# A graph-attention layer's node stage: the transposes of the first norm's rows are put one pipeline step earlier in TensorE's order

**Profile.** How to read it: one execution, slowest core, us unless ns; L and a number is a source line. 1 busy time by engine, 2 the same in 40 slices (tenths; PEclk the granted TensorE clock), 3 DMA queues, 4 the chain that set the end, 5 groups by cost and what they waited for, 6 DMA issues and landing times. The chain is left out here.

```text
span 2467.1 us, 40189 instructions
## 1 busy us (share of the span) xinstructions
PE 2170.3 (88%) x8124; PEld 1349.0 (55%) x8124; DVE 2152.7 (87%) x3763; ACT 1694.3 (69%) x6204; POOL 1412.6 (57%) x1339
## 2 busy tenths in 40 slices
PE   2999999959998899998999899899999459999995
PEld 1887888734444445444444444444444236666663
DVE  6999777769999999999999999999999348999996
ACT  1333333349999999999999999999999304555554
POOL 2101111077766777667777776667765317878875
PEclk9999999979999999999999999999999759999998
DMA  5545555489999999999999999999998324555552
GB/s 144 187 172 178 188 192 194 180 296 384 382 368 352 364 378 367 373 368 370 365 371 366 360 378 364 350 373 383 362 368 313 85 72 136 160 158 159 159 158 83
DMA packets 250755, 676.15 MB, mean 274 GB/s; under 512 B 37308, under 2 KB 67305, under 8 KB 250627
## 3 DMA queue, kind: packets, MB, share of 16 engines
q0 software_dynamic: 145488, 498.99, 54.7%
q1 hardware_dynamic: 105139, 175.98, 21.2%
HBM read 589.72 MB, written 111.37 MB: 284 GB/s over the span
## 5 line engine op out<-in xcount | busy, mean ns | idle before, releaser
L1035 ACT ACTIVATE wv<-kv,zm 128x64 f32<-128x64 f32 x5040 | 1225.2, 338 | 11.9
L994 POOL DMA_INDIRECT kv<-kv_rows,idx x840 | 885.5, 1054 | 370.3 <-issue 226.6
L1115 PE MATMUL twin<-wv,pick 128*128 128x512 f32 x1260 | 644.0, 620 | 89.0 <-ACT wv L1035 85.0
L1172 DVE TENSOR_TENSOR prod<-kv,twin 128x1024 f32<-128x1024 f32 x420 | 509.6, 1213 | 67.4 <-DMA kv<-kv_rows,idx 56.8
L1188 DVE TENSOR_REDUCE score<-prod 128x16 f32<-128x1024 f32 x420 | 508.7, 1211 | 10.9
L1085 PE MATMUL twin<-q_pair,expand 128*128 128x512 f32 x840 | 402.2, 479 | 31.7 <-DMA q_pair<-q_pairs,idx 24.7
L1115 PEld LDWEIGHTS twin<-wv,pick 128*128 128x128 f32 x1260 | 211.1, 189 | 310.6 <-ACT wv L1035 211.3
L1086 PE MATMUL twin<-q_pair,expand 128*128 128x512 f32 x840 | 334.2, 398 | 0.0
L564 POOL DMA_INDIRECT row_of<-starts_rows,tile_i x49 | 49.1, 1002 | 403.1 <-DVE tile_f L485 403.1
L1085 PEld LDWEIGHTS twin<-q_pair,expand 128*128 128x128 f32 x840 | 160.2, 191 | 143.5 <-issue 124.4
L1115 PE MATMUL twin<-wv_dve_tiles,pick 128*128 128x512 f32 x420 | 215.7, 596 | 0.0
(11 more groups left out here) (246 smaller groups left out, 3548.6 us busy)
## 6 DMA issues: line engine op xcount, KB each, us to landing
parts<-part_sb SPq DMA_DIRECT2D x105, 264.0 KB, 6.1
kv_rows<-kv_out SPq DMA_DIRECT2D x49, 512.0 KB, 2.6
q_pairs<-q_split SPq DMA_DIRECT2D x49, 512.0 KB, 3.8
key_b<-key_rows SPq DMA_DIRECT2D x105, 128.0 KB, 7.7
kv<-kv_rows,idx POOLq DMA_INDIRECT x840, 12.1
xt<-in_x_dram SPq DMA_DIRECT2D x49, 256.0 KB, 3.7
q_rows<-q_out SPq DMA_DIRECT2D x49, 256.0 KB
x_one<-in_x_dram SPq DMA_DIRECT2D x49, 256.0 KB, 2.7
```

What stands on the lines that cost most here:

```text
L994: g.indirect_dma_start(out=kv[a.slot][:, n, :], out_offset=None, in_=kv_rows[:, :], in_offset=bass.IndirectOffsetOnAxis(ap=idx[a.slot][:, ...
L1035: last = act.activation(wv[n][:, cols], kv[b.slot][:, n, DM + h * DK:DM + (h + 1) * DK], ACT.Copy, scale=zm[b.slot][:, n, h:h + 1])
L1115: pe.matmul(SUMS[b.half][:, :], pick[b.half][:, n, :], wv[n][:, :], start=n == 0, stop=n == GT - 1).then_inc(sums_done, 1)
L1172: v.tensor_tensor(out=prod[q % 2][:, :].rearrange("p (t d) -> p t d", t=2), in0=kv[c.slot][:, 2 * q:2 * q + 2, 0:DM], in1=EXPANDED[q % 2][ ...
```

**Timings so far.**

| | value |
|---|---|
| median of three runs | 2466.95 us |
| the profiled execution | 2468.85 us, span 2467.1 us |
| granted TensorE clock, mean of the span | 0.967 |
| granted clock from 2060 to 2440 us | 1.00 |
| PE busy in 2140 to 2240 us | 95.58 us, 492 products |
| DVE busy in the same stretch | 92.43 us |
| POOL busy in the same stretch | 80.14 us |
| ACT busy in the same stretch | 55.45 us |

**Computes.**

```python
a = segment_sum(attn[:, :, None] * v[src], dst)      # edge stage, then per node:
o = a.reshape(n, 512) @ Wo
x1 = layernorm(h + o, ln1_g, ln1_b)
f = relu(x1 @ W1 + b1) @ W2 + b2                     # 512 -> 256 -> 512
y = layernorm(x1 + f, ln2_g, ln2_b)
out = layernorm(h + y)                               # no scale, no shift
```

**Change tried.** The four transposes of x1, with their two waits, leave the head of TensorE's step, where they served tile s - FEED, and go between the attention projection and the second layer, where they serve tile s - NORM1, the next one. Each tile's x1 is so turned one step ahead of its first layer. No other engine's list is touched, and no operation is added or removed.

```diff
                     def step(s, k):
                         tf, qf = s - FEED, (k - FEED) % 2
                         ta, qa = s - ATTEND, (k - ATTEND) % 2
-                        if on(tf):
-                            pe.wait_ge(x1_ready, tf + 1)
-                            if from_tile(tf, 1):
-                                pe.wait_ge(x1T_ready, tf)
-                            turn(x1[(k - FEED) % 4], X1_T, x1_turned)
                         if on(ta):
                             pe.wait_ge(attn_ready, ta + 1)
...
                                     last = pe.matmul(O_SUM[:, :], a[qa][:, c, :], w[:, c, :], start=n == 0 and c == 0,
                                                      stop=n == 2 and c == 3)
                             last.then_inc(o_done, 1)
+                        tn = s - NORM1
+                        if on(tn):
+                            pe.wait_ge(x1_ready, tn + 1)
+                            if from_tile(tn, 1):
+                                pe.wait_ge(x1T_ready, tn)
+                            turn(x1[(k - NORM1) % 4], X1_T, x1_turned)
                         if on(tf):
                             pe.wait_ge(hT_ready, 2 * tf + 2)
```

**Predicted.** TensorE bounds the node stage before the change, VectorE after it, near 8.1 us a step. Saving 0.24 us a step over some 47 full steps gives 11 us, so 2456 us, range 2450 to 2463.

**Outcome.** Faster: a run takes 0.55% less time than it did.

The kernel takes 2451.49 us (median of six runs, 2450.24 to 2453.51) against 2466.7 us (six runs, 2462.05 to 2468.29): the ratio is 0.9945, with a 95% interval of 0.9933 to 0.9957. It is 15.2 us faster; the forecast, 2456 us, had been made for a gain of 11 us.

A forecast was written before the change was run, and what follows sets the result against it.

The forecast's parts named there:

- The new bound: Node stage: VectorE becomes the bound near 8.1 us a step, its own step 8.13 us or some 0.08 less.
- TensorE's free step: Node stage: with the hole closed, a TensorE step of 8.33 us could fall to its busy time, 7.97 us.
- The hole: TensorE ahead of the first layer, waiting for ScalarE's copy of turned x1: 0.37 us a step, should close.
- The 11 us: Node stage gain: 0.24 us a step over some 47 full steps; TensorE's hole in full would be 17 us.
- The way to the other side: GpSimd gives x1 later, turn stalls between projection and second layer: 0.3 us a step, 2480 us; slower by over 0.2%: 0.04.
- 2.4 us to spare: Turn's new place after the projection: GpSimd's product ends at 2281.22, the projection at 2283.63.

**Why the prediction was right, and which terms were off.**

**The main cause.** The kernel went from 2466.7 to 2451.49 us, as forecast in direction and within the range of 2450 to 2463. TensorE set the pace of the node stage, and its first layer stood still in every step for ScalarE's copy of the turned x1. Turning x1 one step earlier, between projection and second layer, lets ScalarE make that copy while TensorE does the second layer; the first layer's wait fell from 10.7 us to 0.0 in 240 us, and 42 full steps went from 8.36 to 8.15 us each. That it is this copy, two runs show: with the copy put back after the copy of the attention rows, but x1 still turned early, the kernel took 2512.11 us and the usual step 9.25 us, with TensorE waiting 1.25 us for that copy. VectorE waited there too, for aT_high, the copy of the attention rows; but with VectorE's wait for aT_high taken away in the kernel before, and TensorE's list unchanged, the kernel took 2465.99 us, as long as before (2463.7 us beside it).

**The new bound was named rightly.** The forecast said that VectorE would not follow TensorE all the way, and put its step at 8.13 us, or 0.08 less; it is 8.15 us. With VectorE relieved of about 1 us a step in the kernel after (two operations of the merge cut to 64 of 512 columns), the kernel took 2432.93 us with TensorE 100% busy; with GpSimd relieved of about as much (one sum cut likewise), 2444.56 us, its full steps still 8.07 us and VectorE still the last. So VectorE's own list is some 8.07 us, and GpSimd's powers, which now end no earlier than VectorE needs them, add 0.08 us.

**TensorE's free step was put too high.** For the step without a hole the forecast divided TensorE's busy time by the steps and got 7.97 us. It is 7.74 us. The hole was shown as 0.33 to 0.41 us, but without it the products also run into each other. Taking a step of the kernel before that lasted 8.40 us, and one of the kernel after: from the start of the attention transposes to the first layer 0.50 us instead of 1.01, from there to the projection 1.70 us (2274.54 to 2276.24) instead of 1.80 (2278.80 to 2280.60), and from the turn of x1 to what follows it 0.44 instead of 0.49. The sum is 0.66 us, and 8.40 - 0.66 = 7.74. The Trainium skill, page "Perfetto Trace Analysis", section "Identifying the Most-Contended Engine", says that matmul busy time is a poor measure of the room left, because matmuls are pipelined; this trace agrees, with 95.6 us busy in 100 us that TensorE could do in 93. The error did not reach the time, as VectorE was the bound.

**The end was left out, and the total is partly luck.** The 11 us were 0.24 us a step over 47 full steps. Measured were 0.20 us a step over 42 such steps, 8.6 us, so this term was some 2.7 us too high; the end, which the forecast had no term for, gave 3.3 us, and the two errors nearly cancel. In the first steps, where TensorE ran at 7.74 us a step, the profiles differ by 2.1 us, but most of that goes with a lower granted clock in the profile of the kernel before (0.83 against 1.00 from 2034 to 2044 us): the kernel before with nothing but VectorE's order altered, so with TensorE's old list, and the clock at 1.00 took 40.5 us there, against 40.1 after the change and 42.1 before it. At the end the attention work is over, and before the change TensorE took 6.45 us a step with two holes, one for the copy and one for ScalarE's ReLU, as the timeline of the kernel before shows:

```profile
2433.97 0.65 PE L1647 MATMUL twin<-ident,x 128*128 128x128 f32 x4
...
2435.31 2.05 PE L1669 MATMUL twin<-x1T,w_sb 128*128 128x128 f32 x16 [0.69 <-ACT x1T L1700]
...
2438.08 1.98 PE L1688 MATMUL twin<-w_sb,hT 128*128 128x512 f32 x4 [0.72 <-ACT hT L1747]
```

After it, the turn lies where TensorE waits for the ReLU anyway, and from one first layer to the next it takes 5.1 and 5.2 us:

```profile
2412.47 2.05 PE L1664 MATMUL twin<-x1T,w_sb 128*128 128x128 f32 x16
2414.36 0.60 PE L1647 MATMUL twin<-ident,x 128*128 128x128 f32 x4
2415.24 1.98 PE L1689 MATMUL twin<-w_sb,hT 128*128 128x512 f32 x4 [0.28 <-ACT hT L1748]
...
2417.58 2.05 PE L1664 MATMUL twin<-x1T,w_sb 128*128 128x128 f32 x16
```

So 8.6 + 3.3 + 0.4 = 12.3 us are found in the stage as the change's. The medians differ by 15.2 us, with an interval of 10.6 to 16.5; what they hold beyond 12.3 us is not assigned.

**The way to the other side did not come, but it came near.** The fear was that GpSimd would give x1 too late for the turn at its new place, for which the forecast saw 2.4 us to spare. In the full steps TensorE has no wait there at all; only at the first tile (0.23 us) and in the last few steps does it wait for GpSimd's product, 0.45 us in one of them (2420.08 us). But the 2.4 us were read off a step of the kernel before. In the kernel after, GpSimd's product ended 1.7 us ahead of the turn in the first full steps, where TensorE still ran at 7.74 us, and only some 0.4 us ahead of it (0.16 us in one step) once VectorE set the step.

**What to carry to other kernels.**

When the leading engine waits for another engine's copy of what it has just made, look in its own list for a place half a step earlier where the input is already there, and let the copy run under other work; no operation need be saved. Price the gain by the next engine's own step, not by the hole alone: here TensorE could have had 0.62 us a step and got 0.20, because VectorE's list was that long. Count the first and last steps apart: here the steps at the end, where fewer engines were at work, gave 3.3 us. And read a margin again after the change: the engines shift against each other when another one sets the pace, and of 2.4 us 0.4 were left.

**What the runs showed of the hardware.**

- A wait of TensorE ahead of the first layer cost the idle time shown and some 0.25 us on top, whatever its length. Against 7.74 us with no wait, the step was 8.25 us with 0.25 us shown (first full steps of the kernel before), 8.34 with 0.33 and 8.40 with 0.41 (its later steps), and 9.25 with 1.25 (the kernel with the copy put back). Without the wait the records of the products on its two sides overlap: the first layer starts at 2274.54, the attention transposes end at 2274.70. Ahead of the attention transposes the surcharge was only 0.07 us: 0.35 us shown and a step of 8.16 us, 0.54 and 8.35.
- With a hole of 1.25 us in each step, TensorE's granted clock fell in some steps and not in others with the same hole: 0.84 over 2271 to 2282 us, after 1.91 us from the start of the four attention transposes to the next product. From 2275 to 2277 us it was 0.50, the lower of the two levels, 1.2 instead of 2.4 GHz; the first layer, which began at 2273.22, took 2.96 us instead of 2.05, and the step lasted 1.6 us longer. Three of the 42 full steps were of this kind, each at 0.84 over 11 us. What sets off the fall in one step and not in the next, no run here tells.
- In the kernel after, one step in four takes 8.35 us and the others 8.04 to 8.15, and the loop has four steps a turn: VectorE's second operation starts 0.29 us after the first (2290.18 to 2290.47) instead of 0.11 (2282.05 to 2282.16), with no releaser shown. That it is the turn of the loop was not tried.
